# Small tensors of the second router and of the token factor in the logits' PSUM bank; tables of the second attention in two other slots

## The chip, the cores and the metric

The kernel runs on one core of a Trainium2 chip. Its engines are TensorE (PE; its weight loads are listed apart as PEld), VectorE (DVE), ScalarE (ACT), GpSimd (POOL) and SyncE (SP, which issues the transfers). They run at the same time, each through its own list of instructions in a fixed order, and wait for each other with semaphores. SBUF is the working memory; PSUM is the memory that PE writes to, here eight banks of 512 float32 columns, called `banks`. The metric is the device time of one execution in microseconds (us), the median of several runs.

## What is computed

The reference is a small vision tower on 32 images of 37 tokens and 192 features: patch embedding, then two blocks of attention and a mixture of experts, each behind a layer norm and with a residual. The change touches only the second block:

```python
# second attention, 12 heads: w is the projected, head-split input
logits = sum(w_normed * w_normed, -1) * temp
Pi = softmax(logits, over heads' tokens)                 # token weights
Pi_norm = Pi / (sum(Pi) + 1e-8)                          # token factor 1 / (sum + 1e-8)
dots = einsum('bhn,bhnd->bhd', Pi_norm, w * w)
out = -(w * Pi) / (1 + dots)
h = h + out @ w_out + b_out
# second mixture: two of eight routed experts and a shared one
probs = softmax(x @ router_w); gates, idx = top_k(probs, 2); gates = gates / sum(gates)
dense_g = sum(one_hot(idx) * gates)                      # 8 weights per token
alpha = sigmoid(x @ sg_w + sg_b)
h = h + alpha * shared(x) + (1 - alpha) * sum_e dense_g[e] * expert_e(x)
```

The kernel computes the two normalized gates as sigmoids of the difference of the two largest logits (half a tanh plus a half), so the gate step is a chain of tiny products.

## The kernel before

The images are split into four chunks of eight images: 296 token columns, or four tiles (NP) of 74 tokens (RT). Work runs in eight windows: windows 0 to 3 are the first mixture of the four chunks with 16 tiles each, windows 4 to 7 the second mixture with 18 tiles each. A tile on PE is a product into a bank, which ACT turns with its activation, DVE multiplies by a gate (L1741, `z_raw`; in the second mixture L1728 first multiplies the other half by the gate row), ACT rounds to a high part (L1313, `zh`), POOL subtracts to a low part (L1119, `z`), and PE multiplies back (L1960 to L1965). Matrix products use a high and a low part of every operand; `fp32r` in a row is the rounded part.

Between the tiles of a window stand the steps of the second attention of the next chunk and the routing of the present one. The tables `F2`, `F3`, `C0` and `C1` say at which tile each step is written out, and each engine's list is written from the same tables, so the order on every engine is fixed by hand; nothing is scheduled at run time. The second attention of chunks 0 to 3 is prepared in windows 2 to 5 and ends one window later, where routing and gating also stand.

The steps that matter here are all on DVE:

- `route_dve` (L855): the two largest router logits and their indices, then two comparisons (L876, L877) that give the one-hot masks `m0` and `m1`, held in `rt1`, a part of the tensor `pack` in SBUF.
- `gate_dve` (L879): from ACT's tanh the two gates, their complement, and the products with the masks (L885 to L897). The result `gx1` is turned by PE (L405, `gates_pe`), copied out by DVE (L413) and spread over the partitions by transfers.
- `token_weights` (L1560): the softmax of the token weights, in bank 7, split into `pq_h` and `pq_l`; `hs` is a small SBUF tensor (`token_sums`) for maxima, sums and reciprocals. PE spreads the weights over the head rows (L1874, L1875).
- `token_factor` (L1572): `1 / (sum + 1e-8)`, rounded into `tf` (`token_factor`), and its rest. DVE then multiplies by the spread weights (L1582), POOL multiplies again (L1103, `wn`), DVE reduces (L1586).
- `second_attention_ready` (L1804): once, in window 2 before the attention steps of tile 5: clears `pq_h` and `pq_l`, rounds the head selectors into `heads`, clears `gx1`, writes the group mask `group`. It waits for its last write, since the rest of the program uses them.

Within one engine a step that reads what the step before it wrote waits on a semaphore that the writer raised (`link`, or `gv` in the router). Bank 5 (`MC`) holds the logits of the second router in its first 40 columns, the factor sums (48 columns) and the turned inputs and gates (296 columns), one after another; from window 2 on nothing uses its columns 296 to 511. PE also runs filler products between real ones (`keep_busy`, L2078, into bank 1).

## Time and profile before

| | |
|---|---|
| median of 3 runs | 521.86 us (521.78 to 521.91) |
| profiled execution | 520.81 us, of which its span, first to last instruction, 519.0 us |
| PE busy | 466.3 us, 90% of the span, 4050 matmuls |
| DVE busy | 346.2 us, 67% |
| ACT busy | 275.0 us, 53% |
| POOL busy | 259.8 us, 50% |
| transfers | 29.90 MB, mean 58 GB/s |

PE is the busiest engine and its share is high all along, but busy time of PE holds the fillers too and its spans are modelled. The page gives the chain of work that ended last, which is followed back from the last instruction, at each step to whatever released it. A row of a timeline gives the start and the duration in us, the engine, the line, the operation, the tensor written, the tensors read, their shapes, and in square brackets how long the engine stood idle before it and what ended that. Tensors in PSUM are all called `banks`; every other name is in SBUF. `pack` in rows of L863 to L897 is `rt1` or `gx1`.

### The profile page before, as it was taken

How to read it: one execution, taken by the hardware profiler on the slowest of the kernel's cores; microseconds unless marked ns; L12 is line 12 of the kernel's file. 1: busy time of each engine (PE TensorE's matmuls, PEld its weight loads, DVE VectorE, ACT ScalarE, POOL GpSimd, SP SyncE). 2: the span in 40 equal slices, each digit the busy share in tenths (PEclk: the TensorE clock that was granted, in tenths of full speed). 3: DMA queues.
4: the chain of work that ended last, by engine and by line, in shares of the span. 5: the costliest groups of instructions: out<-in, count | busy, mean ns of one | idle time of the engine just before them, and what ended most of it. 6: DMA issues, size and time to landing. Idle time of an engine off the chain costs nothing.

```text
span 519.0 us, 11120 instructions
## 1 busy us (share of the span) xinstructions
PE 466.3 (90%) x4050; PEld 442.6 (85%) x4050; DVE 346.2 (67%) x1051; ACT 275.0 (53%) x626; POOL 259.8 (50%) x318
## 2 busy tenths in 40 slices
PE   3988988999999999878989799998999999999992
PEld 2978968888998998778878688897999899899992
DVE  4455556546576746687866799889966797665541
ACT  4454465474657367745557637674457534434330
POOL 0844742445345424964557597875635362433331
PEclk9999999699999999999999999999999999999997
DMA  8900010400110023003005243011100030003000
GB/s 312 414 8 0 17 28 23 130 1 1 52 45 1 2 69 134 1 3 92 3 1 171 82 137 113 2 57 43 65 19 1 6 104 19 3 2 105 19 2 18
DMA packets 22071, 29.90 MB, mean 58 GB/s; under 512 B 7404, under 2 KB 17460, under 8 KB 21504
## 3 DMA queue, kind: packets, MB, share of 16 engines
q1 hardware_dynamic: 22016, 29.19, 16.9%
q8 instruction: 32, 0.52, 0.4%
q14 instruction: 23, 0.19, 0.1%
HBM read 28.18 MB, written 0.99 MB: 56 GB/s over the span
## 4 chain that ended last, share of the span: by engine, by line
PE 52%; DVE 20%; ACT 7%; issue 7%; POOL 5%; DVEq 0%; POOLq 0%; ACTq 0%
PE banks L222 22%; PE banks L664 4%; ACT xn L287 2%; DVE z_raw L1741 2%; PE banks L2078 2%; PE banks L1964 2%; PE banks L640 2%; PE banks L1965 2%; PE banks L1960 2%; PE banks L1962 2%; PE banks L1961 2%; DVE score_max_recip L550 2%; PE banks L650 1%; DVE stats L264 1%; DVE ctx_low L1605 1%
## 5 line engine op out<-in xcount | busy, mean ns | idle before, releaser
L1119 POOL TENSOR_TENSOR z<-z_raw,zh 128x296 fp32r<-128x296 f32 x136 | 114.1, 840 | 182.1 <-ACT zh L1313 181.7
L1313 ACT ACTIVATE zh<-z_raw 128x296 fp32r<-128x296 f32 x136 | 60.9, 448 | 82.7 <-DVE z_raw L1741 82.4
L1728 DVE TENSOR_TENSOR z_raw<-gates,banks 128x296 f32<-128x296 f32 (+1 forms) x88 | 40.4, 459 | 32.7 <-PE banks L222 26.4
L1308 ACT ACTIVATE banks<-banks 128x296 f32<-128x296 f32 x72 | 29.1, 405 | 47.9 <-PE banks L222 47.8
L222 PE MATMUL banks<-xh,gate_up_high 128*128 128x296 f32 x144 | 47.0, 327 | 4.4 <-DVE z_raw L1741 3.4
L222 PE MATMUL banks<-xh,big 128*128 128x296 f32 x128 | 34.3, 350 | 9.9 <-DVE z_raw L1741 9.3
L222 PE MATMUL banks<-xl,gate_up_high 128*128 128x296 f32 x144 | 43.1, 299 | 0.0
L222 PE MATMUL banks<-xr,gate_up_low 128*128 128x296 f32 x144 | 43.1, 299 | 0.0
L222 PE MATMUL banks<-xr,gate_up_high 128*128 128x296 f32 x144 | 43.1, 299 | 0.0
L222 PE MATMUL banks<-xh,gate_up_low 128*128 128x296 f32 x144 | 43.0, 299 | 0.0
L1305 ACT ACTIVATE banks<-banks,pack 128x296 f32<-128x296 f32 x64 | 30.6, 479 | 21.0 <-PE banks L222 20.7
L2078 PE MATMUL banks<-const 128*128 128x112 f32 x274 | 35.8, 279 | 0.0
L1741 DVE TENSOR_TENSOR z_raw<-z_raw,banks 128x296 f32<-128x296 f32 x72 | 32.9, 457 | 3.1 <-DVE z_raw L1728 0.5
L2078 PEld LDWEIGHTS banks<-const 128*128 128x128 f32 x274 | 33.8, 196 | 0.0
L2120 PE MATMUL banks<-wtok,patches_high 128*74 128x192 f32 x96 | 25.5, 266 | 9.2 <-DVE wtok L1431 9.0
L222 PEld LDWEIGHTS banks<-xh,gate_up_high 128*128 128x128 f32 x144 | 27.1, 188 | 7.8 <-DVE z_raw L1741 5.6
L287 ACT ACTIVATE xn<-h,nbias,rstd 74x192 f32<-74x192 f32 x64 | 29.8, 541 | 5.5 <-POOL nbias L282 5.5
L222 PEld LDWEIGHTS banks<-xh,big 128*128 128x128 f32 x128 | 20.7, 198 | 14.1 <-DVE z_raw L1741 13.3
L1741 DVE TENSOR_TENSOR z_raw<-gates,banks 128x296 f32<-128x296 f32 x64 | 29.2, 456 | 4.2 <-ACT banks L1305 3.8
L222 PE MATMUL banks<-xr,big 128*128 128x296 f32 x128 | 28.6, 305 | 0.0
L1084 POOL TENSOR_TENSOR gate_up_low<-gate_up_low_raw,gate_up_high 128x512 fp32r<-128x512 f32 x18 | 24.2, 1342 | 7.5 <-ACT down_rest L1246 7.3
L222 PEld LDWEIGHTS banks<-xh,gate_up_low 128*128 128x128 f32 x144 | 27.3, 189 | 0.0
(278 smaller groups left out, 1528.4 us busy)
## 6 DMA issues: line engine op xcount, KB each, us to landing
gates<-gate_rows_of_chunks SPq DMA_DIRECT2D x68, 148.0 KB, 3.7
gate_up_low_raw<-in_w_ffn SPq DMA_DIRECT2D x9, 512.0 KB, 4.5
big_raw<-in_w_ffn SPq DMA_DIRECT2D x3, 1024.0 KB, 14.2
big_raw<-in_patches SPq DMA_DIRECT2D x3, 888.0 KB, 10.8
down_low_raw<-in_w_ffn SPq DMA_DIRECT2D x9, 128.0 KB, 4.2
mid_raw<-in_w_att SPq DMA_DIRECT2D x1, 1152.0 KB, 7.6
mid_raw<-in_patches SPq DMA_DIRECT2D x2, 444.0 KB, 4.0
out<-h SPq DMA_DIRECT2D x4, 222.0 KB
```

Source lines behind the costliest of these rows:

```text
L222: ins = eng.matmul(out, w, m, start=start and i == 0, stop=stop and i == len(seq) - 1)
L287: act.activation(xn_[:, p, 0:D], h1(tile + p), ACT.Identity, bias=nbias[:, p:p + 1], scale=rstd[:, p:p + 1]).then_inc(PREP["xn"].sem, 1)
L664: mm = pe.matmul(out[:, g // 2, g % 2], pts[:, p % 2, g, i, :], vv[:, i, g // 2, g % 2], start=(i == 0), stop=(i == 1))
L1084: pool.tensor_tensor(groups[g].gu_l[:, s], groups[g].gu_raw[:, s], groups[g].gu_h[:, s].bitcast(F32), ALU.subtract).then_inc(g_lo, 1)
L1119: pool.tensor_tensor(zl[:, s % RING1], zg[:, s % RING1], zh[:, s % RING1].bitcast(F32), ALU.subtract).then_inc(low_done, 1)
L1305: act.activation(gate_bank(s), gate_bank(s), ACT.Gelu, bias=pack[:, K_DB + t:K_DB + t + 1]).then_inc(activated, 1)
L1308: act.activation(gate_bank(s), gate_bank(s), ACT.Silu).then_inc(activated, 1)
L1313: act.activation(zh[:, s % RING1], zg[:, s % RING1], ACT.Copy).then_inc(high_done, 1)
L1728: dve.tensor_tensor(z[q:q + n], gates[e][q:q + n], banks[q:q + n, UP, 0:NT], ALU.mult).then_inc(times_up_done, 2 * n // 128)
L1741: dve.tensor_tensor(zg[:, s % RING1], src, gate_bank(s), ALU.mult).then_inc(times_gate_done, 1)
L2078: pe.matmul(banks[:, bank, 400:512], const[:, C_ID:C_ID + 128], const[:, C_ID:C_ID + 112], start=start, stop=start)
L2120: pe.matmul(out, x_high[n % 3][:, s], wt_h[:, w], start=(k == 0), stop=False)
```

## The change

Three things are done.

The small tensors of the second router's gate go to PSUM bank 5, columns 64 to 223 (`rp1`): the two masks, the two indices as floats, the gates `yes` and their complement `no`. Where an instruction would then read two operands from PSUM, one of them gets a place in SBUF: the complement of the second gate is written by an instruction of its own (`no_s`), and the second masked gate goes to SBUF (`m1_s`). So the gate step has one instruction more and its semaphore counts 20 instead of 19. `lg`, `tp`, `th` and the tanh's input and output stay in SBUF.

The sums and the reciprocal of the token factor go to PSUM bank 5, columns 448 to 451 (`hp`). `factor_to_groups` for the high part now reads the unrounded reciprocal, and its output type rounds it.

The function that sets the tables is cut in two. The head selectors, `gx1` and the group mask are set in window 2 before the attention steps of tile 6 instead of tile 5; the two clears are done before those of tile 13, behind the first mixture's gates.

```diff
+    rp1 = banks[0:RT, 5, 64:64 + 40 * NP].rearrange("q (i p e) -> q i p e", i=4, p=NP)
+    hp = banks[:, 5, 448:448 + 2 * (IMG // 4)].rearrange("q (i a) -> q i a", i=2)
...
-        m0, m1, idf, th = rt1[:, 4, :, 0:8], rt1[:, 5, :, 0:8], rt1[:, 6, :, 0:2], rt1[:, 7, :, 0:2]
+        m0, m1, idf, th = rp1[:, 0, :, 0:8], rp1[:, 1, :, 0:8], rp1[:, 2, :, 0:2], rt1[:, 7, :, 0:2]
...
-        m0, m1 = rt1[:, 4, :, 0:8], rt1[:, 5, :, 0:8]
-        half, yes, no, both_g = (rt1[:, 7, :, i:i + 2] for i in (2, 4, 6, 8))
+        m0, m1, half = rp1[:, 0, :, 0:8], rp1[:, 1, :, 0:8], rt1[:, 7, :, 2:4]
+        yes, no = (rp1[:, 3, :, i:i + 2] for i in (4, 6))
+        no_s, both_g, m1_s = rt1[:, 7, :, 6:7], rt1[:, 7, :, 8:10], rt1[:, 5, :, 0:8]
...
-        dve.tensor_scalar(no, yes, -1.0, 1.0, ALU.mult, ALU.add).then_inc(gv.sem, 1)
-        dve.wait_ge(gv.sem, gv.at(c, 15))
-
-        dve.tensor_tensor(both_g[:, :, 0:1], yes[:, :, 0:1], no[:, :, 1:2], ALU.mult).then_inc(gv.sem, 1)
-        dve.tensor_tensor(both_g[:, :, 1:2], no[:, :, 0:1], no[:, :, 1:2], ALU.mult).then_inc(gv.sem, 1)
-        dve.wait_ge(gv.sem, gv.at(c, 17))
+        dve.tensor_scalar(no[:, :, 0:1], yes[:, :, 0:1], -1.0, 1.0, ALU.mult, ALU.add).then_inc(gv.sem, 1)
+        dve.tensor_scalar(no_s, yes[:, :, 1:2], -1.0, 1.0, ALU.mult, ALU.add).then_inc(gv.sem, 1)
+        dve.wait_ge(gv.sem, gv.at(c, 16))
+
+        dve.tensor_tensor(both_g[:, :, 0:1], yes[:, :, 0:1], no_s, ALU.mult).then_inc(gv.sem, 1)
+        dve.tensor_tensor(both_g[:, :, 1:2], no[:, :, 0:1], no_s, ALU.mult).then_inc(gv.sem, 1)
+        dve.wait_ge(gv.sem, gv.at(c, 18))
         dve.tensor_tensor(m0, m0, both_g[:, :, 0:1].to_broadcast([RT, NP, 8]), ALU.mult).then_inc(gv.sem, 1)
-        dve.tensor_tensor(m1, m1, both_g[:, :, 1:2].to_broadcast([RT, NP, 8]), ALU.mult).then_inc(gv.sem, 1)
-        dve.wait_ge(gv.sem, gv.at(c, 19))
-        dve.tensor_tensor(gx1[:, :, 0:8], m0, m1, ALU.add).then_inc(M1["gx"].sem, 1)
+        dve.tensor_tensor(m1_s, m1, both_g[:, :, 1:2].to_broadcast([RT, NP, 8]), ALU.mult).then_inc(gv.sem, 1)
+        dve.wait_ge(gv.sem, gv.at(c, 20))
+        dve.tensor_tensor(gx1[:, :, 0:8], m0, m1_s, ALU.add).then_inc(M1["gx"].sem, 1)
...
-                link(c, dve.tensor_scalar(hs[:, 1, :], hs[:, 1, :], 1e-8, None, ALU.add))
-                link(c, dve.reciprocal(hs[:, 3, :], hs[:, 1, :]))
-                link(c, dve.tensor_copy(tf[:], hs[:, 3, :]))
-                factor_to_groups(pq_h, tf[:].bitcast(F32), pq_split.sem)
-                link(c, dve.tensor_tensor(hs[:, 3, :], hs[:, 3, :], tf[:].bitcast(F32), ALU.subtract))
-                factor_to_groups(pq_l, hs[:, 3, :], pq_split.sem)
+                link(c, dve.tensor_scalar(hp[:, 0, :], hp[:, 0, :], 1e-8, None, ALU.add))
+                link(c, dve.reciprocal(hp[:, 1, :], hp[:, 0, :]))
+                link(c, dve.tensor_copy(tf[:], hp[:, 1, :]))
+                factor_to_groups(pq_h, hp[:, 1, :], pq_split.sem)
+                link(c, dve.tensor_tensor(hp[:, 0, :], hp[:, 1, :], tf[:].bitcast(F32), ALU.subtract))
+                factor_to_groups(pq_l, hp[:, 0, :], pq_split.sem)
...
-            def second_attention_ready():
+            def second_attention_tables():
                 dve.wait_ge(vb_done.sem, vb_done.at(NC - 1, 1))
-                dve.memset(pq_h[:].bitcast(F32), 0.0).then_inc(tables_set, 1)
-                dve.memset(pq_l[:].bitcast(F32), 0.0).then_inc(tables_set, 1)
...
-                dve.wait_ge(tables_set, 5)
+                dve.wait_ge(tables_set, 3)
...
+            def second_attention_ready():
+                dve.memset(pq_h[:].bitcast(F32), 0.0).then_inc(tables_set, 1)
+                dve.memset(pq_l[:].bitcast(F32), 0.0).then_inc(tables_set, 1)
                 dve.wait_ge(tables_set, 9)
...
-                    if w == 2 and t == 5:
+                    if w == 2 and t == 6:
+                        second_attention_tables()
+                    if w == 2 and t == 13:
                         second_attention_ready()
```

In `token_weights` the two sums of L1562 and L1567 are written to `hp` as well, and the reciprocal of L1563 reads it there. What stands in a row on DVE at the three places, by line, operation, tensor written, tensors read, shape and the semaphores waited for:

DVE, window 2, tiles 5 and 6, before. `xa_rest` is the rest of the attention's input, for which PE waits; the rows of `z_raw` are the products of the mixture.

```order
L1637 BN_STATS out_stats_buf<-y_59 74x6 [waits mixture_added] x2
L1806 MEMSET token_weights_high 128x304 [waits value_bias_added]
L1807 MEMSET token_weights_low 128x304
L1809 CAST heads<-const 128x768 [waits const_in]
L1810 MEMSET pack 74x36
L1811 MEMSET image_group 128x4
L1814 MEMSET image_group 32x1 [waits second_attention_tables_set]
L1814 MEMSET image_group 32x1 x3
L326 TENSOR_TENSOR xa_rest<-banks,xa_rest 64x296 [waits norm_xr_high,second_attention_tables_set]
L1741 TENSOR_TENSOR z_raw<-gates_94,banks 128x296 [waits tile_down,gates2_spread,tile_activated]
L1637 BN_STATS out_stats_buf<-y_59 74x6 [waits mixture_added] x2
```

The same place after. (Lines are a few higher after the change: L1641 is L1637 of before, L1745 is L1741, L1647 is L1643.)

```order
L1641 BN_STATS out_stats_buf<-y_59 74x6 [waits mixture_added] x2
L326 TENSOR_TENSOR xa_rest<-banks,xa_rest 64x296 [waits norm_xr_high]
L1745 TENSOR_TENSOR z_raw<-gates_94,banks 128x296 [waits tile_down,gates2_spread,tile_activated]
L1641 BN_STATS out_stats_buf<-y_59 74x6 [waits mixture_added] x2
L1647 BN_AGGR out_mv<-out_stats_buf 74x2 [waits out_stats] x4
L1811 CAST heads<-const 128x768 [waits const_in,value_bias_added]
L1812 MEMSET pack 74x36
L1813 MEMSET image_group 128x4
L1816 MEMSET image_group 32x1 [waits second_attention_tables_set]
L1816 MEMSET image_group 32x1 x3
L1745 TENSOR_TENSOR z_raw<-gates_95,banks 128x296 [waits tile_down,gates3_spread,tile_activated]
```

The nine instructions are gone from in front of `xa_rest` and its `z_raw`; seven of them stand behind the next statistics, in front of the `z_raw` of the next tile.

DVE, window 2, tile 13 and the start of tile 14, after; before, `gx` was followed by `z_raw` at once.

```order
L389 TENSOR_SCALAR rt<-rt 74x4 [waits ffn0_gate_steps]
L390 RECIPROCAL rt<-rt 74x4 [waits ffn0_gate_steps]
L391 TENSOR_TENSOR gx<-rt 74x4x8 [waits ffn0_gate_steps]
L1819 MEMSET token_weights_high 128x304
L1820 MEMSET token_weights_low 128x304
L1745 TENSOR_TENSOR z_raw<-gates_98,banks 128x296 [waits gates6_spread,tile_down,tile_activated,second_attention_tables_set]
L413 COPY gate_rows<-banks 9x296 [waits gate_rows_stored,ffn0_gates_turned]
```

The two clears now stand between the first mixture's gates and the product of tile 13, which also takes over the wait for the tables.

DVE, window 3, the gate step of the first chunk, before, from the first step behind ACT's tanh to the copy of the shared expert's gate:

```order
L885 TENSOR_SCALAR pack<-pack 74x4x2 [waits ffn1_gate_exp]
L887 TENSOR_SCALAR pack<-pack 74x4x2 [waits ffn1_gate_steps]
L890 TENSOR_TENSOR pack<-pack 74x4 [waits ffn1_gate_steps]
L891 TENSOR_TENSOR pack<-pack 74x4
L893 TENSOR_TENSOR pack<-pack 74x4x8 [waits ffn1_gate_steps]
L894 TENSOR_TENSOR pack<-pack 74x4x8
L896 TENSOR_TENSOR pack<-pack 74x4x8 [waits ffn1_gate_steps]
L897 COPY pack<-pack 74x4
```

The same after:

```order
L888 TENSOR_SCALAR banks<-pack 74x4x2 [waits ffn1_gate_exp]
L890 TENSOR_SCALAR banks<-banks 74x4 [waits ffn1_gate_steps]
L891 TENSOR_SCALAR pack<-banks 74x4
L894 TENSOR_TENSOR pack<-banks,pack 74x4 [waits ffn1_gate_steps]
L895 TENSOR_TENSOR pack<-banks,pack 74x4
L897 TENSOR_TENSOR banks<-banks,pack 74x4x8 [waits ffn1_gate_steps]
L898 TENSOR_TENSOR pack<-banks,pack 74x4x8
L900 TENSOR_TENSOR pack<-banks,pack 74x4x8 [waits ffn1_gate_steps]
L901 COPY pack<-banks 74x4
```

One instruction is added, and every instruction that read SBUF alone now reads or writes `banks`. No other engine's list changes.

## Rows read from the trace of the kernel before

**Rows 1.** The chain (page); one stretch: busy us of PE, PEld, DVE, ACT, POOL:

```profile
PE 52%; DVE 20%; ACT 7%; issue 7%; POOL 5%; DVEq 0%; POOLq 0%; ACTq 0%
...
300.00:350.00 50.00, 47.53 (x412) 45.53 (x416) 44.27 (x112) 31.77 (x81) 41.34 (x51) 1.00 0.26 77
```

**Rows 2.** Single lines: shortest/median/longest ns, first and last start, shapes:

```profile
L1741 DVE TENSOR_TENSOR z_raw<-z_raw,banks x72: 439/458/465, 300.3 to 506.3; 128x296 f32<-128x296 f32 x72
L885 DVE TENSOR_SCALAR pack<-pack x4: 171/505/792, 287.7 to 461.8; 74x8 f32<-74x8 f32 x4
L1575 DVE CAST token_factor<-token_sums x4: 171/728/1017, 241.8 to 417.6; 128x2 fp32r<-128x2 f32 x4
L1524 DVE TENSOR_SCALAR const<-const x4: 189/274/321, 223.4 to 403.4; 128x48 f32<-128x48 f32 x4
L1594 DVE TENSOR_SCALAR banks<-banks x4: 216/216/216, 250.7 to 427.2; 128x48 f32<-128x48 f32 x4
L863 DVE TENSOR_SCALAR pack<-banks,pack x4: 214/216/216, 283.9 to 458.7; 74x4 f32<-74x4 f32 x4
```

**Rows 3.** Timeline, gate step of the first chunk (columns as told above):

```profile
287.91 1.27 POOL L1084 TENSOR_TENSOR gate_up_low<-gate_up_low_raw,gate_up_high 128x512 fp32r<-128x512 f32 x1
288.01 1.19 DVE L887 TENSOR_SCALAR pack<-pack 74x8 f32<-74x8 f32 x1
290.46 0.42 PE L405 MATMUL banks<-const,pack 74*9 74x74 f32 x4 [0.88 <-DVE pack L897]
```

**Rows 4.** Timeline, token factor of chunk 1:

```profile
297.47 1.02 DVE L1575 CAST token_factor<-token_sums 128x2 fp32r<-128x2 f32 x1
299.01 0.66 DVE L1551 TENSOR_TENSOR token_weights_low<-token_sums,image_group 128x8 fp32r<-128x8 f32 x1
300.10 0.41 PE L1874 MATMUL banks<-token_weights_high,heads 128*128 128x296 f32 x1 [1.27 <-DVE w L1582]
```

**Rows 5.** Timeline, routing and gate step of the second chunk:

```profile
351.88 0.71 DVE L876 TENSOR_TENSOR pack<-const,pack 74x32 f32<-74x32 f32 x1
352.51 1.30 DVE L877 TENSOR_TENSOR pack<-const,pack 74x32 f32<-74x32 f32 x1
354.32 0.37 PE L222 MATMUL banks<-xh,gate_up_high 128*128 128x296 f32 x1 [1.51 <-DVE z_raw L1741]
354.88 0.72 DVE L885 TENSOR_SCALAR pack<-pack 74x8 f32<-74x8 f32 x1
356.86 0.42 PE L405 MATMUL banks<-const,pack 74*9 74x74 f32 x4 [0.24 <-DVE pack L897]
```

**Rows 6.** Timeline, token factor of chunk 0 and what follows it:

```profile
242.14 0.80 DVE L1577 TENSOR_TENSOR token_sums<-token_sums,token_factor 128x2 f32<-128x2 f32 x1
243.59 1.63 POOL L1103 TENSOR_TENSOR wn<-w,w 128x296 f32<-128x296 f32 x2 [0.67 <-DVE w L1582]
251.83 0.54 PE L222 MATMUL banks<-xh,big 128*128 128x296 f32 x2 [0.74 <-DVE z_raw L1741]
```

**Rows 7.** Timeline, tables in window 2, and DVE's idle time in tile 14:

```profile
207.72 0.31 DVE L1806 MEMSET token_weights_high<- 128x304 f32 x1
208.22 0.48 ACT L1305 ACTIVATE banks<-banks,pack 128x296 f32<-128x296 f32 x1 [0.25 <-PE banks L222]
208.27 0.49 DVE L1809 CAST heads<-const 128x768 fp32r<-128x768 f32 x1
209.82 0.46 DVE L1741 TENSOR_TENSOR z_raw<-gates,banks 128x296 f32<-128x296 f32 x1
210.34 0.54 PE L222 MATMUL banks<-xh,big 128*128 128x296 f32 x2 [1.48 <-DVE z_raw L1741]
238.41 0.45 DVE L413 COPY gate_rows<-banks 9x296 f32<-9x296 f32 x1 [1.08 <-PE banks L405]
```

**Rows 8.** Timeline, PE at the gates of the third and fourth chunk:

```profile
411.81 0.42 PE L405 MATMUL banks<-const,pack 74*9 74x74 f32 x4 [0.90 <-DVE pack L897]
463.79 0.42 PE L405 MATMUL banks<-const,pack 74*9 74x74 f32 x4 [0.29 <-DVE pack L897]
```

More of the change, by code:

```diff
@@ L750, in body @@
               ae=sig("att1_acc_out", 2), po=sig("att1_acc_turned", 2))
-    M1 = new_mix("ffn1", 19, 2)
+    M1 = new_mix("ffn1", 20, 2)
     w_done, w_cp, w_sq = sig("w_done", QJ), sig("w_copied", QJ), sig("w_squared", QJ)
@@ L1561, in token_weights @@
                 dve.wait_ge(l_exp.sem, l_exp.at(c, 1))
-                link(c, dve.tensor_reduce(hs[:, 1, :], lt, X, ALU.add))
-                link(c, dve.reciprocal(hs[:, 2, :], hs[:, 1, :]))
+                link(c, dve.tensor_reduce(hp[:, 0, :], lt, X, ALU.add))
+                link(c, dve.reciprocal(hs[:, 2, :], hp[:, 0, :]))
                 link(c, dve.tensor_tensor(lt, lt, wide(hs[:, 2, :]), ALU.mult))
@@ L1566, in token_weights @@
                 to_groups(pq_h, lt, pq_split.sem)
-                link(c, dve.tensor_reduce(hs[:, 1, :], lt, X, ALU.add))
+                link(c, dve.tensor_reduce(hp[:, 0, :], lt, X, ALU.add))
                 link(c, dve.tensor_tensor(lt, lt, tw[:].bitcast(F32), ALU.subtract))
```

## The prediction

> **What bounds the kernel now.** I read the chain of work that ended last, then the waits of TensorE (PE) one by one, then the timelines around each of them. The chain belongs to PE for 52% and to VectorE (DVE) for 20% [rows 1]: PE runs a fixed order of matmuls, and the end moves when a moment moves in which PE stands still. From 200 us on nearly all such moments end on a DVE step, most of them in the routing, gating and token-weight steps that this change touches. So each term below is: what the DVE step loses, but no more than PE stood idle behind it.
>
> Look next at the small DVE steps. Their shortest time is a fixed floor, yet some copies of the same instruction are many times longer: the cast of the token factor, two elements wide, has 171, 728 and 1017 ns as its shortest, median and longest time; the first gate step 171, 505 and 792 [rows 2]. The large multiplication at L1741 has 72 copies between 439 and 465 ns, although POOL works beside many of them [rows 2]. The difference is where operands lie: L1741 reads one operand from PSUM ("banks"), the stretched steps read and write SBUF only. The timeline tells who holds them: POOL's subtraction starts at 287.91 and ends at 289.18, the gate step L887 starts at 288.01 and ends at 289.20 [rows 3]. A small step that needs SBUF on both sides, or two SBUF inputs, ends when POOL's running instruction ends. The change gives nearly all of these steps a PSUM operand.
>
> **The change part by part.** All terms are against the profiled execution, 520.81 us (span 519.0); the median of the runs is 521.86, 1.05 more, which I add at the end.
>
> *Gate step of the first chunk.* L887 took 1.19 us [rows 3] where its kin at the floor take 0.17: 1.02 too much. PE stood idle 0.88 before the transposes of the gates [rows 3]; the fillers ahead of them are done by then, so all 0.88 goes. In the second chunk L885 took 0.72, 0.55 over its floor, and PE idled 0.24 [rows 5]: 0.24. In the fourth chunk L885 was the longest copy, 0.79 [rows 2], PE idled 0.29 [rows 8]: 0.29. In the third the steps were already at their floor and PE idled 0.90 there [rows 8] because they come late; here the added instruction (L887 becomes two) costs, between 0.08 (two independent ones overlap) and its own floor 0.17: I take 0.2 with the price of PSUM beside it.
>
> *Routing step of the second chunk.* L876 and L877 took 0.71 and 1.30 [rows 5], together 2.01 against some 0.37 at the floor of one-operand-in-PSUM work of this size. PE idled 1.51 before 354.32 [rows 5]: 1.5. L870, which keeps both inputs in SBUF, still waits.
>
> *Token factor.* Chunk 1, counted from 0: L1575 took 1.02 and the second product of L1551 0.66 [rows 4], 0.85 and 0.49 too much, 1.34; PE idled 1.27 before 300.10 [rows 4]: 1.27. What is late next is POOL, whose own work then follows nearly without a gap. Chunk 0: the subtraction L1577 took 0.80 [rows 6], 0.63 over a floor of about 0.17; POOL had idled 0.67 for the product behind it, and PE idles 0.74 before 251.83, after that POOL work [rows 6]: 0.63. Chunks 2 and 3: the cast loses about half a microsecond each, but PE does not wait behind it: nothing.
>
> *Tables.* Nine instructions stood between two statistics and the rest-subtraction of window 2, tile 5, from 207.72 on [rows 7]. The z product behind them started at 209.82 [rows 7]; without them it waits for ScalarE's activation, 208.22 plus 0.48, so 208.70 [rows 7]: 1.1 earlier, out of PE's idle 1.48 [rows 7]. In the new slot, one tile later, the cast of the heads (0.49 [rows 7]) meets POOL's z product, and I allow 0.4 for it: 0.7 net. The two clears, 0.31 for the first [rows 7] and as much for its twin, move in front of the z product of tile 13; who would wait is ScalarE's rounding of that product and, two tiles on, PE. DVE idles 1.08 just behind [rows 7], so they cost nothing; were that cover gone, 0.6.
>
> *The price of PSUM.* 21 small steps a chunk now touch PSUM. PE waits behind about 70 of the 84 (token weights in 4 chunks: 12, token factor in two: 12, routing in three: 9, gates in four: 36). The trace has the same scale instruction in SBUF, 189 ns at its shortest, and in PSUM, 216 [rows 2], both 48 wide: 27, of which about half is its width. The far end is L863, a scalar step from PSUM, four wide: 216 against 171 for L885 at its floor [rows 2], 45, though it reads one more operand. I take 13 a step, because the first pair differs in nothing but the place, its width apart: 0.9; the bounds are 0 and 45, that is 0 and 3.2.
>
> A page stands against that. The Trainium skill (Perfetto Trace Analysis, Optimizing Scalar/DVE Operations) puts the data-access overhead of a DVE operation at about 60 ns on SBUF and 125 on PSUM. By that, an estimate of 65 a step, the 70 steps would cost 4.6 and the time would be about 521.2; the pair of rows just named does not agree with it.
>
> *Sum.* 0.88 + 0.24 + 0.29 + 1.5 + 1.27 + 0.63 + 0.7 = 5.5, less 0.2 and 0.9: 4.4. 520.81 - 4.4 = 516.4; with 1.05, **517.4**.
>
> **The rivals.** *The gain of the early part is given back.* From 300 to 350 POOL is busy 41.3 of 50 us and DVE 44.3 [rows 1]. If that stretch sets its own pace, what was won before 300 (0.88, 1.27, 0.63, 0.7) is waited for again, and 1.5 + 0.24 + 0.29 remains, less about 0.5 for PSUM and the added step: 1.5, so 520.3. For it: POOL leaves only 8.7 of those 50 us. Against: most of POOL's work there is released by PE's, so it starts earlier too.
>
> *PSUM steps are dear; the slower side.* Places: the four gate chains, where PE waits for the ninth of nine dependent steps. From (5.5 - 0.2) / 70 = 76 ns a step the gain is gone; at 100 ns the 70 steps cost 7.0, and the time is 521.86 + 1.7 = 523.6. At the far row, 45, it is 519.7. Against it speaks the 189 and 216 pair. The page's 65 a step is this rival short of the turning point; it alone has half of the chance that I give the rival below.
>
> *It does not do what it says*: a step with one PSUM operand still waits for POOL. Then only the tables gain 0.7, and PSUM and the added step cost 1.1: 522.3. Against it stand the 72 copies of L1741 that never exceed 465 ns, though these have one SBUF input and one PSUM input; a step with an SBUF input alone and a PSUM output has no row.
>
> **How the numbers follow.** A measurement of this kernel can tell about 0.2%, 1.0 us, from no change. Forecast: 0.70, between 515.3 (all idle time named goes, 6.3 us, PSUM free) and 519.7. Given back: 0.17, around 520.3, over half of it still faster by 0.2%. PSUM dear: 0.06, of it 0.03 slower. No release: 0.07, of it 0.04 slower. Faster 0.80, same 0.13, slower 0.07. The range holds the forecast and most of the second case: 515.3 to 520.6.
>
> **What would show it.** In the profile after: the cast of the token factor, the first gate steps and the two comparisons of the routing all within 30 ns of their floor in every chunk, while POOL runs. PE's waits for the gates at most 0.3 in the first, second and fourth chunk, and longer by 0.2 in the third. PE's wait of 1.48 near 210 below 0.6. L870 still stretched in one or two chunks. Wrong would be: PSUM steps 45 ns or more over their SBUF floor; new PE waits on POOL between 300 and 345 as large as those removed; the cast of the heads stretched by over a microsecond in its new place; or stretched copies of the DVE steps that keep two SBUF inputs (L1653, L1605) growing by as much.

## The result and the profile after

The changed kernel took 515.04 us, the median of 4 runs (514.85 to 515.16). The ratio to before is 0.9874, with a 95% interval of 0.9851 to 0.9897. The interval also takes in a fourth run of before, made beside these, of 519.13 us, 2.7 below the three on which the forecast stood. Forecast was 517.4 with a range from 515.3 to 520.6: the sign was right, and the time lies 0.26 below the range. The profiled execution took 515.08 us, its span 513.3.

Page of the changed kernel: busy time by engine, TensorE's granted clock in 40 slices, the chain that ended last by engine.

```profile
PE 459.4 (90%) x4050; PEld 436.9 (85%) x4050; DVE 340.4 (66%) x1055; ACT 274.2 (53%) x626; POOL 258.7 (50%) x318
...
PEclk9999999999999999999999999999999999999997
...
PE 48%; DVE 21%; ACT 9%; issue 8%; POOL 5%; DMA 1%; DVEq 0%; POOLq 0%; SPq 0%; ACTq 0%
```

VectorE is busy 5.8 us less, although it has four instructions more: its stretched steps are short. TensorE is busy 6.9 us less with the same 4050 matmuls, which no edit of VectorE's operands explains. The granted clock goes with it: a second profile of the changed kernel (e6 below), with a low clock from 228 to 236 us, has 462.3. Before, the page had this row (the eighth slice, 91 to 104 us, stands at 6):

```profile
PEclk9999999699999999999999999999999999999997
```

Stretches of the profile of before (us, busy time of PE, PEld, DVE, ACT and POOL with their instructions, then the granted clock, the DMA share and GB/s):

```profile
84.00:88.00 4.00, 3.05 (x35) 2.78 (x35) 1.35 (x6) 1.88 (x5) 0.00 (x0) 1.00 0.01 3
88.00:92.00 4.00, 4.00 (x40) 4.00 (x38) 2.54 (x9) 2.14 (x4) 0.00 (x0) 0.61 0.47 166
92.00:96.00 4.00, 4.00 (x27) 4.00 (x27) 2.41 (x11) 1.73 (x4) 2.26 (x5) 0.50 0.74 244
96.00:100.00 4.00, 4.00 (x22) 4.00 (x21) 2.27 (x7) 2.18 (x6) 1.73 (x3) 0.61 0.29 82
...
232.00:236.00 4.00, 4.00 (x21) 4.00 (x20) 1.77 (x8) 3.06 (x6) 2.56 (x4) 0.57 0.00 0
```

The same stretches of the changed kernel:

```profile
84.00:88.00 4.00, 3.05 (x29) 2.78 (x28) 2.44 (x13) 2.39 (x5) 0.00 (x0) 1.00 0.00 0
88.00:92.00 4.00, 3.86 (x53) 3.73 (x54) 1.86 (x7) 2.89 (x5) 0.00 (x0) 1.00 0.21 70
92.00:96.00 4.00, 3.72 (x37) 3.36 (x36) 3.86 (x17) 1.69 (x4) 1.95 (x3) 1.00 0.71 244
...
232.00:236.00 4.00, 3.56 (x30) 3.28 (x29) 1.92 (x10) 3.63 (x6) 1.12 (x2) 1.00 0.00 0
```

From 88 to 100 us TensorE of before ran at or near the lower of its two levels (0.50 is 1.2 GHz, 1.00 is 2.4), after it had stood idle 0.34 us before 85.2 and 0.61 before 86.6. The changed kernel has the same two idle moments and kept the full clock. The code up to 200 us is the same in both. A second low stretch, 232 to 236, follows the 3.08 us of idle TensorE before 230.86; the changed kernel idles as long there, and in this profile its clock stays up. In e6, the same kernel, it fell there:

```profile
228.00:232.00 4.00, 3.60 (x15) 3.60 (x16) 2.58 (x9) 2.17 (x4) 3.09 (x4) 0.50 0.01 4
232.00:236.00 4.00, 4.00 (x26) 4.00 (x25) 2.54 (x11) 2.96 (x6) 0.09 (x1) 0.69 0.00 0
```

The steps that the change touches, in the changed kernel (shortest, median and longest ns):

```profile
L1579 DVE CAST token_factor<-banks x4: 159/160/160, 240.0 to 413.1; 128x2 fp32r<-128x2 f32 x4
L888 DVE TENSOR_SCALAR banks<-pack x4: 155/160/166, 285.2 to 456.5; 74x8 f32<-74x8 f32 x4
L890 DVE TENSOR_SCALAR banks<-banks x4: 166/166/167, 285.4 to 456.7; 74x4 f32<-74x4 f32 x4
L878 DVE TENSOR_TENSOR banks<-const,banks x4: 191/192/193, 283.4 to 455.3; 74x32 f32<-74x32 f32 x4
L872 DVE TENSOR_TENSOR pack<-pack x4: 163/317/1014, 282.2 to 454.3; 74x4 f32<-74x4 f32 x4
```

Against [rows 2] the cast went from 171, 728 and 1017 ns to 159, 160 and 160, and the first gate step from 171, 505 and 792 to 155, 160 and 166. The subtraction on line 872 still has two SBUF inputs and is still stretched, up to 1014.

TensorE's waits in the changed kernel (timeline; start, duration, and in brackets the idle time and what ended it):

```profile
208.25 0.54 PE L222 MATMUL banks<-xh,big 128*128 128x296 f32 x2 [0.17 <-DVE z_raw L1745]
210.25 0.40 PE L1972 MATMUL banks<-z,big 128*128 128x296 f32 x1 [0.64 <-POOL z L1123]
212.22 0.52 PE L222 MATMUL banks<-xa_high,mid 128*128 128x296 f32 x2 [1.17 <-POOL mid L1094]
236.70 0.53 PE L222 MATMUL banks<-xh,big 128*128 128x296 f32 x2 [0.64 <-DVE z_raw L1745]
350.09 0.38 PE L222 MATMUL banks<-xh,gate_up_high 128*128 128x296 f32 x1 [1.71 <-POOL down_rest L1084]
407.20 0.42 PE L405 MATMUL banks<-const,pack 74*9 74x74 f32 x4 [0.94 <-DVE pack L901]
```

The waits of 0.88 [rows 3], 1.27 [rows 4] and 0.29 [rows 8] are gone. The 1.48 of [rows 7] is 0.17, with two POOL waits behind it. The 1.51 of [rows 5] has a successor of 1.71, which POOL's last subtraction of a weight group ends. The third chunk's gate wait is 0.94, where it was 0.90.

To see where time was won, I took the start of ScalarE's rounding of z (L1313 in before), instruction by instruction, and subtracted the profile of before. E1 to e12 are the experiments below: tables alone (e1), token factor alone (e2), router alone (e3), more (e8, e10), and before (e12) and after (e11) with fillers. Us; minus is earlier than before.

| at, in before | passed since the column ahead | after | e1 | e2 | e3 | e8 | e12 | e11 | e10 |
|---|---|---|---|---|---|---|---|---|---|
| 199.6 | the untouched front | -1.73 | -2.83 | 0.29 | 0.10 | -2.01 | -2.36 | -0.18 | -0.70 |
| 204.8 | (untouched) | -0.77 | -2.58 | 1.07 | 0.72 | -1.86 | -1.70 | 0.65 | -0.08 |
| 223.2 | tables | -1.45 | -3.27 | 1.08 | 0.73 | -2.65 | -1.67 | -0.04 | -0.77 |
| 241.6 | clears; low clock at 232 | -1.82 | -2.26 | 1.07 | 0.71 | -1.60 | -2.52 | -0.42 | -1.52 |
| 244.3 | token factor, chunk 0 | -2.47 | -2.24 | 0.43 | 0.71 | -2.25 | -2.51 | -1.06 | -2.17 |
| 290.7 | gates, first chunk | -3.83 | -2.29 | 0.39 | -0.64 | -3.58 | -2.54 | -2.45 | -3.54 |
| 309.3 | token factor, chunk 1 | -5.27 | -2.30 | -1.06 | -0.46 | -5.01 | -2.55 | -3.87 | -4.94 |
| 345.8 | (untouched stretched steps) | -4.39 | -0.98 | 0.36 | 0.24 | -4.76 | -1.13 | -2.34 | -3.31 |
| 381.6 | routing and gates, second chunk | -4.57 | -0.70 | 1.55 | 0.06 | -6.48 | -0.67 | -2.37 | -5.03 |
| 413.4 | gates, third chunk | -4.62 | -0.78 | 1.47 | 0.05 | -6.50 | -0.73 | -2.40 | -5.08 |
| 436.7 | token factor, chunk 3 | -4.84 | -0.81 | 1.26 | 0.00 | -6.72 | -0.75 | -2.62 | -5.29 |
| 461.2 | | -5.22 | -1.18 | 1.24 | -0.37 | -7.10 | -0.76 | -3.00 | -5.67 |
| 469.5 | gates, fourth chunk | -5.72 | -1.19 | 1.26 | -0.87 | -7.61 | -0.77 | -3.50 | -6.17 |

Of the 5.72, 1.73 were there at 199.6 us, ahead of the first touched instruction (207.72). They are a sum: the changed kernel reached 84 us 1.26 later than before, and between 84 and 100 us, where the clock of before is low, it won 3.0. Over that stretch after, e1, e6 and e8, all at clock 1.00 and without added fillers, each win 2.96 or 2.97 on before (ScalarE's steps at 84.1 and 99.9), wherever they started. Between 199.6 and 204.8, untouched too, the changed kernel lost 0.96: ScalarE waited for a transfer of weights, and TensorE behind it for ScalarE.

```profile
200.72 0.85 ACT L1255 ACTIVATE mid<-mid_raw 128x768 fp32r<-128x768 f32 x1 [0.99 <-DMA mid_raw<-in_w_wo_r]
203.47 0.26 PE L296 MATMUL banks<-const,xn 74*128 74x74 f32 x1 [1.20 <-ACT xn L287]
```

In the profile of e6 ScalarE stands idle 0.06 before the same step, and 0.04 is lost. The same wait, within 0.04 us, is what each other column loses in the 204.8 row: 0.81 in e2, 0.65 in e3, 0.86 in e11. So the changed kernel gained 3.99 behind 199.6 us and 4.95 behind 204.8, against 4.4 forecast. Some 0.85 of it, an estimate, is the second low stretch of before: that is what e12, which has fillers there and no part of the change, gains between 223.2 and 241.6.

### The profile page after: what moved, and what is told of

Same layout as the page of the kernel before. It is cut to its first block, busy times and chain, and to the rows that moved or that the text cites. A ratio compares the mean times of both kernels' runs of the same rounds, so it can differ in the third digit from the quotient of the medians.

```text
span 513.3 us, 11125 instructions
## 1 busy us (share of the span) xinstructions
PE 459.4 (90%) x4050; PEld 436.9 (85%) x4050; DVE 340.4 (66%) x1055; ACT 274.2 (53%) x626; POOL 258.7 (50%) x318
## 4 chain that ended last, share of the span: by engine, by line
PE 48%; DVE 21%; ACT 9%; issue 8%; POOL 5%; DMA 1%; DVEq 0%; POOLq 0%; SPq 0%; ACTq 0%
PE banks L222 21%; DVE z_raw L1745 3%; ACT xn L287 3%; PE banks L664 3%; PE banks L640 2%; PE banks L1972 2%; PE banks L1968 2%; PE banks L1973 2%; PE banks L1970 2%; PE banks L1969 2%; DVE score_max_recip L550 2%; PE banks L2086 2%; POOL z L1123 1%; DVE stats L264 1%; DVE ctx_low L1609 1%
## 5 line engine op out<-in xcount | busy, mean ns | idle before, releaser
L222 PE MATMUL banks<-xh,big 128*128 128x296 f32 x128 | 33.1, 340 | 9.5 <-DVE z_raw L1745 8.8
L1745 DVE TENSOR_TENSOR z_raw<-z_raw,banks 128x296 f32<-128x296 f32 x72 | 32.9, 457 | 3.4 <-DVE z_raw L1732 0.5
L1745 DVE TENSOR_TENSOR z_raw<-gates,banks 128x296 f32<-128x296 f32 x64 | 29.1, 455 | 4.2 <-ACT banks L1309 3.8
L222 PEld LDWEIGHTS banks<-xh,big 128*128 128x128 f32 x128 | 19.6, 189 | 14.2 <-DVE z_raw L1745 13.5
```

The source lines that it names most:

```text
L222: ins = eng.matmul(out, w, m, start=start and i == 0, stop=stop and i == len(seq) - 1)
L1745: dve.tensor_tensor(zg[:, s % RING1], src, gate_bank(s), ALU.mult).then_inc(times_gate_done, 1)
```

## Experiments: is the base of the sum a fixed number?

Two readings were open: the change alone is worth 6.8 us, or it is worth about 4 to 5 and the rest is low clock that before has by chance. Before with more fillers (TensorE products into unused columns) ahead of the low stretch:

```diff
-            keep_busy(12, 1, True)
+            keep_busy(15, 1, True)
             gates_pe(pe, M0, 0, MISC0)
             probs_pe(pe, 1, 0)
+            keep_busy(6, 1, True)
```

> The kernel before with nine more filler matmuls (0.12 us each) in the idle 0.34 and 0.61 us of TensorE at 85.2 and 86.6 us, just ahead of the stretch from 88 to 100 us where the granted clock was 0.61, 0.50 and 0.61 in the profile of before. Theory A (of the 6.8 us between the medians some 2.7 are that low-clock stretch, which the code of the change does not touch): the clock stays at 1.00 from 88 to 100, and the time is 518.8 to 519.5. Theory B (the change gives all 6.8, the low clock costs nothing that counts, since the idle time behind it absorbs it): 521.5 to 522.5.

Measured 521.61 (518.92 to 523.62, 12 runs) against 522.25 for before (35 runs); ratio 0.9983 (0.9954 to 1.0013). The forecast of 518.8 to 519.5 missed. The clock in its profile was 1.00 from 88 to 100, and TensorE was 1.96 earlier at 199.6. But a filler takes 0.24 us, not 0.12 (two matmuls each): nine of them fill 2.2 us where 0.95 was idle, and its profile has a low stretch at 228 to 236 as well. Inconclusive on the total. What it brought was the 35 runs of before: 518.92 to 525.3, where the three runs behind the forecast lay within 0.13 us of each other.

Smaller fillers, and ten in the idle 3.08 us as well:

```diff
-            keep_busy(12, 1, True)
+            keep_busy(13, 1, True)
             gates_pe(pe, M0, 0, MISC0)
             probs_pe(pe, 1, 0)
+            keep_busy(2, 1, True)
...
-    BUSY_FIRST = {(0, 8): 8, (0, 14): 8, (1, 6): 3, (1, 8): 8, (1, 13): 3, (1, 14): 5, (2, 14): 4}
+    BUSY_FIRST = {(0, 8): 8, (0, 14): 8, (1, 6): 3, (1, 8): 8, (1, 13): 3, (1, 14): 5, (2, 13): 10, (2, 14): 4}
```

> The kernel before with fillers no longer than the idle time they stand in (one filler is two matmul records, 0.24 us): one before the gates at 85.2, two at 86.6, and ten in the 3.08 us of idle TensorE before 230.9, behind which the granted clock fell to 0.57 in 232 to 236. Theory A: no low clock at 88 to 100 and none at 231; TensorE's wait for the token weights near 241 comes 1 to 1.5 us earlier relative to 231, and the median lies 2.5 to 4 below that of before. Theory B (the low clock costs nothing that counts): within 0.7 of before.

Measured 520.24 (519.46 to 522.23, 12 runs); before beside it 522.02; ratio 0.9973 (0.9947 to 0.9998). TensorE was 2.8 earlier at 199.6 and the wait for the token weights came 0.86 earlier relative to 231 (1 to 1.5 expected), so theory A's mechanism holds, though the total moved 1.8 rather than 2.5: this profile lost 1.1 near 204, in the wait for the transfer of weights told above, and 1.3 between 319 and 346, on which more in the last section. The same kernel again, on the chip of the next runs:

> The kernel before with the thirteen fillers, once more and on the same chip as the changed kernel with them. Both theories: 519.5 to 521 at the median, and no run above 523.

Measured 519.39 (518.55 to 522.17, 12 runs); before beside it 522.27; ratio 0.9947 (0.9923 to 0.9971): 2.9 us from fillers alone, and just below the 519.5 that both theories had as their least. Stretches of this kernel's profile:

```profile
88.00:92.00 4.00, 3.86 (x54) 3.73 (x52) 2.47 (x9) 2.79 (x5) 0.00 (x0) 1.00 0.36 117
92.00:96.00 4.00, 3.72 (x33) 3.37 (x33) 3.86 (x16) 2.19 (x6) 2.41 (x6) 1.00 0.68 209
...
232.00:236.00 4.00, 3.54 (x31) 3.32 (x31) 1.95 (x10) 3.71 (x7) 0.90 (x2) 1.00 0.00 0
```

Where before had 0.61, 0.50 and 0.57, the clock is 1.00. Then the changed kernel as it is, in more runs:

> The changed kernel as it is, against many runs of before on the same chip (an earlier call had 35 of before from 518.9 to 525.3, median 522.25). Theory A (the change itself is worth about 4.0, the rest of the 6.8 was low clock in the runs of before in stretches that the change doesn't touch and that are chance): median 4.0 to 4.6 below that of before, with a spread as wide as that of before, several us. Theory B (all 6.8 belong to the change): 6 to 7 below the median of before, with the runs within 1 us of each other.

Measured 516.64 (515.0 to 520.95, 11 runs); before beside it 522.02; ratio 0.9895 (0.9865 to 0.9926), that is 3.9 to 7.0 us. The spread is 6 us wide, as theory A said; the difference of 5.4 lies between the two theories. The median of these runs, 516.64, would have been inside the forecast's range. And the changed kernel with the thirteen fillers, the same edit as above:

> The changed kernel with the same thirteen fillers (one at 85, two at 86.6, ten in the 3.08 us of idle TensorE before 229.4) as the kernel before has in the run beside this one, so that both keep the clock up in the two places where it fell by chance. Theory A (the change itself is worth 4.6 to 5.1, term by term of the traces, the rest of the 6.8 was the clock): the median is 4.3 to 5.3 below that of before with the fillers (520.24 in an earlier call), 515.0 to 515.9. Theory B (the change is worth 6.8 by itself): 513.0 to 513.9.

Measured 515.06 (514.18 to 517.31, 6 runs), on the chip of the second run of before with fillers (519.39): 4.3 less, inside theory A's range. The means differ by 4.1, with a 95% interval of about 2.7 to 5.5 from the spread of the 6 and the 12 runs. Theory B's 6.8 is outside. The profile of e11 is the slowest of its six runs: it has a low stretch at 72 to 76 us (0.62), ahead of the fillers, which cost it 1.1.

Over 73 of the 74 runs of before beside the experiments (the other took 526.97 at 0.965), time and mean granted clock go together (correlation -0.82): the 21 runs with a clock of 0.988 or more have a median of 520.5, the 24 with 0.980 or less 523.5.

## Experiments: the parts alone

```diff
-                    if w == 2 and t == 5:
+                    if w == 2 and t == 6:
+                        second_attention_tables()
+                    if w == 2 and t == 13:
                         second_attention_ready()
```

> Only the tables and clears of the second attention moved, all else as before. The trace after shows TensorE 1.31 us earlier at 210 and most of it lost again by 213 (new waits on POOL's z product of 0.64 and a wait near 203). Theory A: from TensorE's wait near 160 us to the end this kernel gains 0.0 to 0.5 us over before; the total is 521.4 or, in an execution with no low clock at 88 to 100 us, 518.7. Theory B (each part gives in full, and their sum is 6.8): a gain of 0.7 to 1.3 behind 160 us.

Measured 520.25 against 522.25, ratio 0.9972 (0.9939 to 1.0005), an interval that takes in no change at all. In the trace the tables give 0.69 between 204.8 and 223.2, where the prediction said 0.7, and the changed kernel gives 0.68. Behind that this profile lost 1.0 to a deeper low clock (0.50 in 228 to 232) and 1.3 to a stretched step near 322, so that behind 199.6 us it falls back by 1.64, where theory A had a gain of up to 0.5 and theory B of 0.7 to 1.3. Neither is shown by the total; the 0.69 stands in the trace alone.

```diff
+    hp = banks[:, 5, 448:448 + 2 * (IMG // 4)].rearrange("q (i a) -> q i a", i=2)
...
-                link(c, dve.tensor_copy(tf[:], hs[:, 3, :]))
-                factor_to_groups(pq_h, tf[:].bitcast(F32), pq_split.sem)
+                link(c, dve.tensor_copy(tf[:], hp[:, 1, :]))
+                factor_to_groups(pq_h, hp[:, 1, :], pq_split.sem)
```

and the other steps of `token_factor` and the two sums of `token_weights` with it, as the change has them.

> Only the small tensors of the token weights and the token factor go to PSUM. Theory A: behind 160 us a gain of 1.2 to 1.9 (0.63 at 252, 1.27 at 300, part of it given back near 320), the total 520.3 or, without the low clock at 88 to 100 us, 517.6. Theory B: a gain of 2.5 or more behind 160 us. A third, that PSUM costs 65 ns a step: 24 steps cost 1.6, and the gain is 0.3.

Measured 519.93, ratio 0.9959 (0.9928 to 0.9991). In the table: 0.64 at 244 and 1.45 at 309, as in the changed kernel (0.65 and 1.44); then 1.42 is lost up to 346 and 1.2 more in a stretch with a low clock (0.91 and 0.66 from 352 to 360), so that this one profile ends 0.97 later behind 199.6 us, where a gain of 1.2 to 1.9 was expected. The median, 2.3 lower, and the two terms bear theory A; with 65 ns a step the two terms could not come out whole.

```diff
+    rp1 = banks[0:RT, 5, 64:64 + 40 * NP].rearrange("q (i p e) -> q i p e", i=4, p=NP)
...
-    M1 = new_mix("ffn1", 19, 2)
+    M1 = new_mix("ffn1", 20, 2)
```

and the functions `route_dve` and `gate_dve` as the change has them.

> Only the small tensors of the second router go to PSUM. Theory A: behind 160 us a gain of 1.4 to 2.2 (0.88, 0.24 and 0.29 for the gates; of the 1.5 before the routing of the second chunk nearly nothing, since the transfer of the last weight group then ends as late), the total 520.0 or, without the low clock at 88 to 100 us, 517.3. Theory B: 2.9 or more behind 160 us, the 1.5 in full. A third, that PSUM costs 65 ns a step: 45 steps cost 2.9 and nothing is gained.

Measured 519.97, ratio 0.9964 (0.9936 to 0.9992). Gates of the first chunk 1.35, of the fourth 0.50; the second chunk's routing and gates together 0.18, where the prediction had 1.74 and theory A 0.24. These terms sum to 2.03, as theory A said, with the first chunk above and the second below its figure; its 1.4 to 2.2 behind 160 us is 0.97 in this profile, since 0.62 was lost near 204 and 0.70 more up to 346.

## Experiments: what the change lost again

The clears ahead of the last gate steps of tile 13, where VectorE waits 2.06 us for ScalarE's exponential:

```diff
+                    if w == 2 and t == 13:
+                        second_attention_ready()
                     if w + 1 < NC:
                         gates_of(t, w + 1, GATES0)
...
-                    if w == 2 and t == 13:
-                        second_attention_ready()
```

> The changed kernel with the two clears ahead of the last gate steps of tile 13 instead of behind them, where VectorE is idle for 2.06 us (231.75 to 233.81) as it waits for ScalarE's exponential. Theory A (the clears, 0.64 together, hold back the z product at 236.19 and all that follows): TensorE's wait of 0.64 at 236.7 goes, its wait for the token weights near 239.4 comes 0.5 to 0.65 earlier, and the total is 0.4 to 0.65 below the changed kernel. Theory B (they are covered, as the prediction had it): no difference.

Measured 516.87 (6 runs), beside 516.64 for the changed kernel on the same chip: no difference to be seen, in the total, whose spread of 4 to 6 us cannot tell 0.4, or, since its profile has a low clock at 232 to 240, in the trace. The pair with fillers decides it: between 233 and 241.6 the changed kernel (e11) gains 0.39 on before, with the clears earlier (e10, below) it gains 0.76. So the clears cost 0.4 when the clock is up, one profile against one. Where it was low in both, less: over the same steps e6 lost 1.20 on before and e8, with the clears earlier, 1.04. The prediction had them at nothing, and 0.6 without cover.

The large part of the last weight group's transfer ahead of the wait for the output norm, on top of that:

```diff
             def group(g):
                 G, f = groups[g], a["w_ffn1"]
-                sp.dma_start(G.gu_raw[:], f[:, 0:2 * SZ_GU].rearrange("q (s n) -> q s n", s=2)
-                             [:, :, 512 * g:512 * g + 512]).then_inc(g_in[g], 16)
+                if g == NGR - 1:
+                    sp.wait_ge(fh.sem, fh.at(NC - 1, NP))
+                else:
+                    group_wide(g)
...
+            def group_wide(g):
+                G, f = groups[g], a["w_ffn1"]
+                sp.dma_start(G.gu_raw[:], f[:, 0:2 * SZ_GU].rearrange("q (s n) -> q s n", s=2)
+                             [:, :, 512 * g:512 * g + 512]).then_inc(g_in[g], 16)
...
                 if g == NGR - 1:
-                    sp.wait_ge(fh.sem, fh.at(NC - 1, NP))
+                    group_wide(g)
                 group(g)
```

> As the kernel with the clears earlier, and besides the 512 KB part of the last weight group's transfer issued before the wait for the output norm of the last chunk (its 192 KB of small tensors still wait). Theory A (the gain of 1.5 before the routing of the second chunk is held back by this transfer, for which ScalarE waits 2.03 and TensorE then 1.71 at 350): ScalarE's wait shrinks to 1.0 or less, TensorE's to 0.7 or less, and the total falls by 0.5 to 1.0 more. Theory B (the late end at 350 is POOL's own work, which starts no earlier): no further gain.

Measured 514.02 (512.66 to 515.97, 6 runs), 2.6 below the changed kernel. ScalarE in the changed kernel (timeline):

```profile
343.91 1.06 ACT L1248 ACTIVATE gate_up_high<-gate_up_low_raw 128x1024 fp32r<-128x1024 f32 x1 [2.03 <-DMA down_rest_raw<-in_w_dn_r]
```

ScalarE, then TensorE, with the transfer earlier:

```profile
341.74 1.06 ACT L1255 ACTIVATE gate_up_high<-gate_up_low_raw 128x1024 fp32r<-128x1024 f32 x1 [0.23 <-DMA down_rest_raw<-in_w_dn_r]
...
348.17 0.37 PE L222 MATMUL banks<-xh,gate_up_high 128*128 128x296 f32 x1 [0.16 <-POOL down_rest L1091]
```

ScalarE's wait for the transfer fell from 2.03 to 0.23 and TensorE's from 1.71 to 0.16. In the table the second chunk now gives 1.72, the 1.5 and 0.24 of the prediction, 1.54 more than in the changed kernel. Theory A, by more than it expected.

All of it with the fillers:

> The changed kernel with the clears earlier, the large part of the last weight group issued earlier, and the thirteen fillers. Theory A (the losses are separate: 1.7 to 1.9 for the weight group, 0.4 to 0.5 for the clears where the clock is up, and the clock): the median 1.8 to 2.5 below the changed kernel with the fillers, 512.5 to 513.7. Theory B (a loss taken away is waited for later): within 1.0 of it.

Measured 512.86 (511.62 to 514.66, 6 runs): 2.2 below the changed kernel with fillers, 9.4 below before (522.27); ratio 0.9827 (0.9796 to 0.9857). It beats both kernels.

## Experiment: the price of PSUM by itself

Fourteen dependent steps of one shape at the start of the gate chain, seven in PSUM, seven in SBUF, the first of which still reads PSUM:

```diff
+        for x in (rp1[:, 2, :, 4:6], rt1[:, 4, :, 4:6]):
+            for i in range(7):
+                dve.wait_ge(gv.sem, gv.at(c, n))
+                dve.tensor_scalar(x, x if i else idf, 0.5, 0.5, ALU.mult, ALU.add).then_inc(gv.sem, 1)
+                n += 1
```

> The changed kernel with fourteen added steps at the start of each gate chain, each dependent on the one before: seven scale steps 74x8 that read and write PSUM, then seven of the same shape that read and write SBUF (their values are used by nobody). By the prediction's 13 ns a step the distance from start to start is 13 ns longer in PSUM; by the far bound 45, by the page's overheads 65; by the rows of the changed kernel, 0 to 5. Where POOL works beside them the SBUF steps are stretched and the PSUM steps are not.

Its added line, by shape of operand (shortest, median and longest ns):

```profile
L891 DVE TENSOR_SCALAR banks<-banks x28: 160/170/171, 286.9 to 465.9; 74x8 f32<-74x8 f32 x28
L891 DVE TENSOR_SCALAR pack<-pack x24: 168/169/302, 288.5 to 467.3; 74x8 f32<-74x8 f32 x24
```

The third chunk, undisturbed by POOL (timeline):

```profile
410.37 1.39 DVE L891 TENSOR_SCALAR banks<-banks 74x8 f32<-74x8 f32 x7
411.79 0.16 DVE L891 TENSOR_SCALAR pack<-banks 74x8 f32<-74x8 f32 x1
411.98 1.18 DVE L891 TENSOR_SCALAR pack<-pack 74x8 f32<-74x8 f32 x6
413.19 0.17 DVE L895 TENSOR_SCALAR banks<-pack 74x8 f32<-74x8 f32 x1
```

Seven steps in PSUM go from 410.37 to 411.79, 203 ns from start to start; six in SBUF from 411.98 to 413.19, 202. PSUM costs nothing here beyond a few ns. In the first chunk one SBUF step took 302 ns beside POOL; none of the 28 in PSUM exceeded 171. The one execution took 526.26: the fourteen steps add 2.8 us to the gate chain of every chunk.

## Why the prediction was right and wrong

**The base: taken for a fixed number, and this put the time outside the range.** The step that failed is the last line of the sum, 520.81 - 4.4 = 516.4, plus 1.05 to the median of three runs. It took the base for a number known to 0.13 us and had no term for TensorE's clock. It is a draw from 518.9 to 525.6, depending on low stretches of the clock and a few collisions that no edit touches. The three runs of before lay in the middle of that, the four of the changed kernel at the bottom of its own spread (514.85 to 520.95): eleven more have a median of 516.64, inside the range. The four ran at a mean clock of 0.990 to 0.994, the eleven at 0.973 to 0.991. Whether the four were luck or belong to their chip is not shown. Beside each other on one chip (e6), the lowest run of before was 519.10 and the lowest of the changed kernel 515.00: 4.1 apart. The low stretch from 88 to 100 stood in the profile of before, but no row of [rows 1 to 8] shows the clock there, so its 3.0 us (four profiles at clock 1.00 against before, from 84 to 100 us) were in neither the sum nor the lower end. Nor is the lower end its own sum: 521.86 - 6.3 is 515.6, not 515.3.

**The size of the change: right in sum, from terms that partly missed each other.** Forecast 4.4; 3.99 behind 199.6 us and 4.95 behind 204.8 in the traces; 4.1 (2.7 to 5.5) with the same fillers in both; 5.4 (3.9 to 7.0) without. That it came out is partly luck: the routing gave 1.6 and the clears 0.4 less than forecast, the gates, the token factor and the price of PSUM together some 2 more. Whether the change also makes the low stretches rarer, which would explain the last number, stays open.

**Why the steps were stretched: right.** Every step with a PSUM operand is at its floor, one with an SBUF input alone and a PSUM output (L888) too; L872 with two SBUF inputs is not. One thing was drawn too narrow: a step can be held past several instructions of POOL, not only past the one that runs (3.12 us below, 5.57 in the last section). The rival "it does not do what it says" falls. The Trainium skill (SBUF — State Buffer, SBUF: two separate sides) says that GpSimd and a VectorE operation in a two-port mode or, against a GpSimd instruction that reads SBUF, with two SBUF inputs take a shared pair of ports for a whole instruction and block each other; the 1017 ns that became 160 agree. Whether the cast, with its one SBUF input, ran in such a mode no run here shows.

**Term by term.** Tables 0.7: 0.68. One sign of being wrong that the prediction named did come here, in other profiles of the same tables: the cast of the heads took 3.12 us in e6 and e8, while POOL ran one instruction after the other, and 0.57 in the profile above.

```profile
208.05 3.12 DVE L1811 CAST heads<-const 128x768 fp32r<-128x768 f32 x1
```

It cost nothing that the record shows: between 204.8 and 223.2 e6 and e8 gain 0.78 and 0.79. Token factor 0.63 and 1.27: 0.65 and 1.44; that of the fourth chunk, put at nothing, gave 0.22. Gates of the first chunk 0.88: 1.36, and of the fourth 0.29: 0.50. The steps were sized by TensorE's idle time just ahead of them, but an earlier end of VectorE's chain also shortens the waits behind (TensorE's next one, 0.79 at 295.18 in before, became 0.59 at 291.37). Where the rest of the two came from is not shown. The third chunk, a loss of 0.2: none to be seen.

**The routing of the second chunk: wrong.** 1.5 and 0.24 were forecast, 0.18 came. TensorE's idle 1.51 [rows 5] had a second cause close behind the first: the last weight group, whose transfer is issued only when the output norm is done. The prediction asked "what is late next" for the token factor and not here. e8 shows it: with the transfer earlier, 1.72.

**The given-back rival: partly true.** Between 309 and 346 the changed kernel lost 0.88 of 5.27 (0.23 in the profile of e6). That differs from profile to profile of one kernel, so it is no fixed pace of the stretch; the largest part of it is chance at steps that keep two SBUF inputs: three copies of `ctx_low` (L1605), which the change does not touch, take 3.23 us here and 2.55 both in before and in e6, which is nearly 0.7 of the 0.88. New waits of TensorE on POOL in that stretch, which the prediction named as a sign of being wrong, did not come: 0.89 where before has 0.96.

**PSUM: mis-sized.** 13 ns a step, 0.9 in all, was too much: some 2 ns by e13. The far bound of 45 and the dear rival fall. The 65 a step worked out from the Trainium skill (Perfetto Trace Analysis, Optimizing Scalar/DVE Operations) does not appear in dependent steps of this size. The pair of rows that gave 27 differed in more than the place.

**The clears: mis-sized.** Nothing forecast, 0.4 where the clock is up: the cover named, VectorE's idle 1.08 ahead of the copy of the gates [rows 7], lies behind the z product of tile 13, and the clears stand ahead of it; TensorE waits for that product at 236.70.

## What to carry to other kernels

Small dependent steps on VectorE that run beside GpSimd gain from one PSUM operand, at no price that this kernel shows. Before summing terms against one profiled time, read the granted clock in the untouched stretches and price what it costs there: a median of a few close runs can be off. Here the four of the changed kernel lay 1.6 us below the median of the eleven that came later, a third of what the change is worth. For each wait that goes, look for the next release of the same instruction; a transfer issued late can hold back all of it.

## What was not expected of the hardware

The clock falls after some idle moments and not after others of the same length. Nine profiles have 0.34 to 0.36 and 0.60 to 0.61 us of idle TensorE at 85 to 88 us; in five (before, e2, e3, e7, e13) the clock then fell to between 0.50 and 0.72 for most of 88 to 100, in four it stayed at 1.00. In the five profiles with fillers there it never fell. What decides among the nine is open. Behind the 3.07 us of idle TensorE near 230 it fell in nine of the ten profiles without fillers there, and not in the profile of the changed kernel that is shown above; with ten fillers, which leave 0.86 idle, it stayed up in all four.

Two copies of an untouched step can cost 1.3 us or nothing. In the first run of before with fillers (timeline, VectorE and the instructions of POOL beside it):

```profile
321.47 5.57 DVE L1646 SCALAR_TENSOR_TENSOR y<-y,out_mv,pack 74x192 f32<-74x192 f32 x2
...
321.31 1.28 POOL L1084 TENSOR_TENSOR gate_up_low<-gate_up_low_raw,gate_up_high 128x512 fp32r<-128x512 f32 x1
322.54 0.73 POOL L1075 TENSOR_TENSOR down_low<-down_low_raw,down_high 128x256 fp32r<-128x256 f32 x1
...
325.66 0.83 POOL L1119 TENSOR_TENSOR z<-z_raw,zh 128x296 fp32r<-128x296 f32 x1
326.68 1.49 POOL L1084 TENSOR_TENSOR gate_up_low<-gate_up_low_raw,gate_up_high 128x512 fp32r<-128x512 f32 x1 [0.19 <-ACT down_rest L1246]
```

The same step over the whole of before, and its place there:

```profile
L1646 DVE SCALAR_TENSOR_TENSOR y<-y,out_mv,pack x16: 406/410/1321, 164.1 to 330.6; 74x192 f32<-74x192 f32 x16
```

```profile
323.94 2.12 DVE L1646 SCALAR_TENSOR_TENSOR y<-y,out_mv,pack 74x192 f32<-74x192 f32 x2
```

POOL ran six instructions without a gap from 321.31 to 326.49; VectorE's pair ended only behind them, after 5.57 us. In before the same pair took 2.12. TensorE then starts its next product 1.8 us later (0.5 of which comes back). In all, this pair took 1.45 to 2.13 us in six of the fourteen profiles (before, the changed kernel twice, e3, e8, e13) and 4.87 to 5.57 in eight. Which of the two comes up is open; in the columns e1 and e11 it makes up all of what the 345.8 row loses, in e2, e12 and e10 it shares the row with the `ctx_low` copies told above, and in the changed kernel and e3 it is mostly those.
